# Preamble of a four-layer conditional residual kernel: the order of the w2 fetch, of the N1A product, of the small inputs and of the bias sums

### What is the reference?

```python
def reference(x, itok_B_0_7, bias, itok_B_0_3, itok_B_1_198, itok_B_0_6, L0_w, W_base, Wt, A, B_w, Wp, scaling, L2_w, W3, A3, Bm, scalings3):
    # L0: a 64x64 channel matrix and a bias, one of 8 per batch
    x = x + einsum('bct,bcd->bdt', x, L0_w[itok_B_0_7]) + bias[itok_B_0_7][:, :, None]
    # L1: W_base, and rank 16 behind Wt and Wp, one of 4 adapters per batch
    l = einsum('bsr,bor->bso', einsum('bsj,brj->bsr', x @ Wt.T, A[itok_B_0_3]), B_w[itok_B_0_3])
    x = x + x @ W_base.T + (l @ Wp.T) * scaling[itok_B_0_3][:, None, None]
    # L2: a 64x64 channel matrix, one of 200 per batch
    x = x + einsum('bct,bcd->bdt', x, L2_w[itok_B_1_198])
    # L3: W3, and rank 16, one of 8 adapters per batch
    xa = einsum('btd,brd->btr', x, A3[itok_B_0_6])
    x = x + x @ W3.T + einsum('btr,bor->bto', xa, Bm[itok_B_0_6]) * scalings3[itok_B_0_6][:, None, None]
    return x
```

### What was edited?

Sixteen rows of w2 (the first two groups) are gathered, stored and fetched first, and all 128 rows are gathered afterwards; their store to HBM moves behind the stores of the R table and the fetches of x for pairs 4 and 5. The product of W_base and A3 for `pg` reads W_base as loaded, and A3 is added to the result instead of the identity to W_base. The scales and the index columns come in one array, `w0t` is laid out by the host, and the picking matrix `qat` comes from a transposition in place of four products. The products of bias and w2 are summed on GpSimd, where VectorE summed them before. Some steps on ScalarE and VectorE change their order, and the last `g_low` stands ahead of the last but one output. The host side (the arrays' layouts) and renamed semaphores are left out here, as are the other seven calls of `add_prod`, all taken out, and the two sums into `beta_f` on VectorE.

```diff
+            sp.dma_start(small_sb[:, :], small).then_inc(loaded["small"], 16)
...
             sp.wait_ge(w2_plus_i, 1)
-            sp.dma_start(w2_batch[0:first, :], w2_rows[0:first, :]).then_inc(w2_first_stored, 16)
+            sp.dma_start(w2_batch[0:FIRST, :], w2_rows[0:FIRST, :]).then_inc(w2_first_stored, 16)
+            sp.wait_ge(w2_first_stored, 16)
+            for h in range(2):
+                fetch_w2(h, h)
             store_r_table(0, r_hi_ready, r_hi, q3_hi)
-            sp.wait_ge(w2_first_stored, 16)
-            fetch_w2(0, 0)
             store_r_table(1, r_lo_ready, r_lo, q3_lo)
-            fetch_w2(1, 1)
-            sp.dma_start(w2_batch[first:B, :], w2_rows[first:B, :]).then_inc(w2_stored, 16)
             for t in range(GP, GP + 2):
                 sp.wait_ge(x_ready, t - GP + 1)
                 fetch_x(t, t - GP)
+            sp.wait_ge(w2_plus_i, 2)
+            sp.dma_start(w2_batch[FIRST:B, :], w2_rows[FIRST:B, :]).then_inc(w2_stored, 16)
...
             pe.wait_ge(loaded["a3t"], 16)
-            pe.wait_ge(n1_ready, 1)
+            pe.wait_ge(loaded["wbase"], 16)
...
-            accumulate(bank[6][:, 0:128], both_q, lambda k: a3t_sb[:, k, :]).then_inc(qat_done, 1)
...
-            pe.wait_ge(qat_ready, 1)
+            pe.wait_ge(qa_rows_ready, 1)
+            nc.tensor.matmul(bank[5][0:E1 * RK, 128:256], qa_rows[:, :], ident[:, :], start=True, stop=True).then_inc(qat_done, 1)
...
             last.then_inc(pg_done, 1)
+
+            pe.wait_ge(n1_ready, 1)
...
             n13_product(0)
             n13_product(1)
-            n13_product(2)
             pe.wait_ge(ones_r_ready, 1)
             pe.wait_ge(pg_ready, 1)
+            pe.wait_ge(qat_ready, 1)
             accumulate(bank[5][:, 0:2 * RANKS], lambda k: ones_r[:, :], lambda k: pg[:, :, k, :]).then_inc(v_done, 1)
+            n13_product(2)
             pe.wait_ge(pg_f_ready, 2)
             channel_products(0, 0, 0)
             n13_product(3)
+            pe.wait_ge(pick_e_ready, 1)
+            nc.tensor.matmul(bank[4][:, 0:B], qat_sb[:, :], pick_e[0:64, :], start=True, stop=True).then_inc(picked_done, 1)
+            pe.wait_ge(n13_ready, 1)
+            z_product(0, 0, 0)
             channel_products(0, 0, 1)
-            pe.wait_ge(pick_e_ready, 1)
...
-                    if isinstance(h, int) and t == 0:
+                    if isinstance(h, int) and t == 1:
                         pe.wait_ge(beta_ready, 2)
...
-            act.dma_start(scale1_sb[:, :], scale1.to_broadcast([128, E1])).then_inc(loaded["scales"], 16)
-            act.dma_start(scale3_sb[:, :], scale3).then_inc(loaded["scales"], 16)
-            act.dma_start(cond_at[:, :], conditions).then_inc(loaded["cond"], 16)
-            act.dma_start(subj_at[:, :], subjects.rearrange("o b -> b o")).then_inc(loaded["subj_at"], 16)
-            act.dma_start(adapters_sb[:, :, :], adapters.to_broadcast([128, 2, B])).then_inc(loaded["adapters"], 16)
             act.dma_start(subj_i[:, :], subjects).then_inc(loaded["subjects"], 16)
             for copy in range(2):
-                act.dma_start(w0_f[64 * copy:64 * copy + 64, :, :], w0t.rearrange("s d c -> d s c")
-                              ).then_inc(loaded["w0"], 16)
+                act.dma_start(w0_f[64 * copy:64 * copy + 64, :, :], w0t).then_inc(loaded["w0"], 16)
+            act.dma_start(adapters_sb[:, :, :], adapters.to_broadcast([128, 2, B])).then_inc(loaded["adapters"], 16)
...
+            act.wait_ge(loaded["subjects"], 16)
+            first_subjects = [load_subjects(0, j) for j in range(GP)]
+            act.wait_ge(combo_ready, 1)
+            first_combos = [load_combos(t) for t in range(2)]
+            act.wait_ge(w0_f_ready, 1)
+            nc.scalar.copy(w0_table[:, :, :], w0_f).then_inc(w0_hi_ready, 1)
             act.wait_ge(q3_ready, 1)
             nc.scalar.copy(q3_hi, q3_sb).then_inc(r_hi_ready, 1)
             for ac in range(E3 // 2):
                 act.wait_ge(r_f_ready, ac + 1)
                 nc.scalar.copy(r_hi[:, ac, :], r_f[:, ac, :]).then_inc(r_hi_ready, 1)
+            x_high(0, 0, 1)
             act.wait_ge(pg_f_ready, 2)
             nc.scalar.copy(pg[:, 0, :, :], pg_f[:, :, :]).then_inc(pg_hi_ready, 1)
-            act.wait_ge(w0_f_ready, 1)
-            nc.scalar.copy(w0_table[:, :, :], w0_f).then_inc(w0_hi_ready, 1)
-            x_high(0, 0, 1)
+            act.wait_ge(w0_table_ready, 1)
+            for j in range(GP):
+                pair_w0(first_subjects[j], 0, j)
...
-            act.wait_ge(loaded["subjects"], 16)
-            act.wait_ge(w0_table_ready, 1)
-            for j in range(GP):
-                pair_w0(load_subjects(0, j), 0, j)
+            n13_high(0)
             w2_high(0, 0)
-            n13_high(0)
-            act.wait_ge(combo_ready, 1)
             act.wait_ge(u_table_ready, 4 * KT)
-            gather_u(load_combos(0), 0, 0)
+            gather_u(first_combos[0], 0, 0)
             n13_high(1)
             x_high(1, 1, 1)
             n13_high(2)
-            gather_u(load_combos(1), 1, 1)
-            for j in range(2):
-                pair_w0(load_subjects(1, j), 1, j)
+            gather_u(first_combos[1], 1, 1)
+            x_high(2, 2, 1)
             n13_high(3)
             z_swap(0, 0)
             l_high(0, 0)
-            for j in range(2, GP):
+            w2_high(1, 1)
+            for j in range(GP):
                 pair_w0(load_subjects(1, j), 1, j)
-            x_high(2, 2, 1)
-            w2_high(1, 1)
             act.wait_ge(sum_done, 1)
             nc.scalar.copy(sum_f, bank[7][:, :]).then_inc(sum_ready, 1)
...
-            dve.wait_ge(loaded["wbase"], 16)
-            for k in range(KT):
-                diag = slice(128 * k, 128 * k + 128)
-                last = nc.vector.tensor_tensor(wbase_sb[:, k, diag], wbase_sb[:, k, diag], ident[:, :], ALU.add)
-            last.then_inc(n1_ready, 1)
+            dve.wait_ge(w2_gathered, 16)
+            nc.vector.tensor_scalar(w2_rows[0:FIRST, 0:C * C:C + 1], w2_rows[0:FIRST, 0:C * C:C + 1], 1.0, None, ALU.add
+                                    ).then_inc(w2_plus_i, 1)
...
-            nc.vector.tensor_copy(pg_f[:, :, E1 * RK:], bank[4][:, :].rearrange("p (m r) -> p m r", m=KT)).then_inc(pg_f_ready, 1)
+            nc.vector.tensor_tensor(pg_f[:, :, E1 * RK:], bank[4][:, :].rearrange("p (m r) -> p m r", m=KT), a3t_sb, ALU.add
+                                    ).then_inc(pg_f_ready, 1)
...
-            dve.wait_ge(qat_done, 1)
-            nc.vector.tensor_copy(qat_sb[:, :], bank[6][:, 0:128]).then_inc(qat_ready, 1)
+            nc.vector.tensor_copy(qa_rows[:, :], bank[5][:, 0:64]).then_inc(qa_rows_ready, 1)
...
-            nc.vector.tensor_scalar(q3_sb, q3_sb, scale3_sb[:, 0:1], None, ALU.mult).then_inc(q3_ready, 1)
...
+            nc.vector.tensor_scalar(q3_sb, q3_sb, scale3_sb, None, ALU.mult).then_inc(q3_ready, 1)
+            for k in range(KT):
+                diag = slice(128 * k, 128 * k + 128)
+                last = nc.vector.tensor_tensor(wbase_sb[:, k, diag], wbase_sb[:, k, diag], ident[:, :], ALU.add)
+            last.then_inc(n1_ready, 1)
             dve.wait_ge(loaded["w0"], 32)
...
+            dve.wait_ge(qn_done, 1)
+            nc.vector.tensor_copy(qn_sb, bank[7][:, :]).then_inc(qn_ready, 1)
+            dve.wait_ge(qn_ready, 1)
+            for ac in range(E3 // 2):
+                dve.wait_ge(r_done, ac + 1)
+                nc.vector.tensor_tensor(r_f[:, ac, :], bank[ac][:, :], qn_sb, ALU.add).then_inc(r_f_ready, 1)
+            dve.wait_ge(r_hi_ready, 1)
+            minus_hi(q3_lo, q3_sb, q3_hi).then_inc(r_lo_ready, 1)
+            for ac in range(E3 // 2):
+                dve.wait_ge(r_hi_ready, ac + 2)
+                minus_hi(r_lo[:, ac, :], r_f[:, ac, :], r_hi[:, ac, :]).then_inc(r_lo_ready, 1)
+            dve.wait_ge(w2_gathered, 32)
+            nc.vector.tensor_scalar(w2_rows[:, 0:C * C:C + 1], w2_rows[:, 0:C * C:C + 1], 1.0, None, ALU.add).then_inc(w2_plus_i, 1)
+            dve.wait_ge(pg_done, 2)
+            nc.vector.tensor_copy(pg_f[:, :, 0:E1 * RK], bank[6][:, 0:256].rearrange("p (m r) -> p m r", m=KT)).then_inc(pg_f_ready, 1)
+            dve.wait_ge(w0_hi_ready, 1)
+            minus_hi(w0_table[64:128, :, :], w0_f[64:128, :, :], w0_table[64:128, :, :]).then_inc(w0_table_ready, 1)
+            dve.wait_ge(qat_done, 1)
+            nc.vector.tensor_copy(qat_sb[:, :], bank[5][0:E1 * RK, 128:256]).then_inc(qat_ready, 1)
             dve.wait_ge(pg_hi_ready, 1)
             dve.wait_ge(pg_f_ready, 2)
             minus_hi(pg[:, 1, :, :], pg_f[:, :, :], pg[:, 0, :, :]).then_inc(pg_ready, 1)
-            dve.wait_ge(w0_hi_ready, 1)
-            minus_hi(w0_table[64:128, :, :], w0_f[64:128, :, :], w0_table[64:128, :, :]).then_inc(w0_table_ready, 1)
...
-            def add_prod(chunk):
-                dve.wait_ge(prod_ready, chunk + 1)
-                nc.vector.reduce_sum(beta_part[:, :, chunk],
```

(111 more changed lines are left out.)

### What did one profiled run look like?

One profiled execution on the slowest core, in us unless ns is written; L12 is line 12 of the kernel. 1 busy time (PEld: TensorE's weight loads), 2 busy tenths in 40 slices (PEclk: granted clock), 3 DMA queues, 4 the chain that ended last, 5 costly groups with the idle time before them and its releaser, 6 DMA issues. The chain is left out here.

```text
span 361.8 us, 7660 instructions
## 1 busy us (share of the span) xinstructions
PE 341.0 (94%) x1608; PEld 275.5 (76%) x1608; DVE 254.9 (70%) x509; ACT 228.3 (63%) x631; POOL 176.8 (49%) x277
## 2 busy tenths in 40 slices
PE   6799669599999999999999999999999999999994
PEld 6756235488888888888888888888888888888882
DVE  2659776787777777777777777777777777777643
ACT  1023554577777777777777777777777777776640
POOL 1203243555555556555555565555555555555420
PEclk9899959899999999999999999999999999999999
DMA  7997924678888978988798888888888888886532
GB/s 200 392 355 187 355 85 130 164 207 251 245 247 247 253 241 234 257 252 240 228 263 253 242 235 255 238 251 235 256 238 252 233 260 234 256 241 197 172 121 88
DMA packets 55603, 84.00 MB, mean 232 GB/s; under 512 B 23953, under 2 KB 24338, under 8 KB 54946
## 3 DMA queue, kind: packets, MB, share of 16 engines
q1 hardware_dynamic: 48512, 64.51, 60.1%
q0 software_dynamic: 5296, 18.91, 17.4%
q10 hardware_dynamic: 1778, 0.40, 0.5%
HBM read 62.03 MB, written 21.76 MB: 232 GB/s over the span
## 5 line engine op out<-in xcount | busy, mean ns | idle before, releaser
L421 PE MATMUL bank<-n,x_hl 128*128 128x512 f32 x768 | 189.5, 395 | 0.0
L421 PEld LDWEIGHTS bank<-n,x_hl 128*128 128x128 f32 x768 | 140.3, 189 | 28.8
L885 POOL TENSOR_TENSOR zs<-zw 128x128 f32<-128x128 f32 x64 | 46.3, 724 | 111.2 <-DVE zw L716 111.1
L726 DVE SCALAR_TENSOR_TENSOR out_sb<-s_sb,beta_cols,bank 128x512 f32<-128x512 f32 x64 | 47.8, 747 | 65.8 <-issue 48.0
L861 POOL DMA_INDIRECT r_sb<-r_table,r_at x64 | 65.4, 1023 | 10.1 <-issue 3.7
L385 PE MATMUL bank<-g_hl,l_hl 128*128 128x512 f32 x192 | 54.5, 392 | 1.6 <-DVE g_hl L582 1.6
L472 ACT CAST w_b<-w_table 128x64 fp32r x128 | 25.4, 243 | 48.4 <-issue 48.3
L582 DVE TENSOR_TENSOR x_hl<-x_f,x_hl 128x512 fp32r<-128x512 f32 x64 | 49.6, 775 | 4.6 <-ACT x_hl L489 3.0
L502 ACT CAST g_hl<-bank 128x512 fp32r<-128x512 f32 x64 | 37.3, 582 | 16.0 <-PE bank L426 15.9
L466 ACT CAST u_sb<-u_table 128x256 fp32r x128 | 45.5, 402 | 0.5 <-issue 0.3
L582 DVE TENSOR_TENSOR g_hl<-bank,g_hl 128x512 fp32r<-128x512 f32 x64 | 43.8, 684 | 0.9 <-ACT g_hl L502 0.9
(11 more groups left out here) (104 smaller groups left out, 309.1 us busy)
## 6 DMA issues: line engine op xcount, KB each, us to landing
x_f<-xt SPq DMA_DIRECT2D x64, 256.0 KB, 2.9
s_sb<-sum_batch SPq DMA_DIRECT2D x128, 128.0 KB, 3.6
out<-out_sb SPq DMA_DIRECT2D x64, 256.0 KB, 3.2
w_f<-w_batch SPq DMA_DIRECT2D x32, 128.0 KB
r_table<-r_sb SPq DMA_DIRECT2D x2, 1024.0 KB, 5.8
w_batch<-w_rows SPq DMA_DIRECT2D x1, 1792.0 KB, 10.6
u_table<-wpt SPq DMA_DIRECT2D x2, 512.0 KB, 6.4
wbase_sb<-wbase SPq DMA_DIRECT2D x1, 1024.0 KB, 9.5
```

The source lines that it names most:

```text
L421: nc.tensor.matmul(g_ps[even][:, :], x_hl[j][:, k, xp, :], n13[:, k, np_, :], start=(k == 0 and xp == 0 and np_ == 0), stop=False)
L726: nc.vector.scalar_tensor_tensor(out_sb[slot], s_sb[slot][:, :], beta_cols[:, bass.ds(t, 1)], out_ps[even][:, :], ALU.mult, ALU.add).then_ ...
L885: nc.gpsimd.tensor_tensor(zs[even][:, :], zw[even][:, 0:128], zw[even][:, 128:256], ALU.add).then_inc(zs_ready, 1)
```

### What were the times without the change?

| | |
|---|---|
| time before, median of 3 | 364.38 us (363.13 to 364.73) |
| profiled execution | 363.89 us, its span 361.8 us |
| TensorE matmul busy | 341.0 us, 94% |
| VectorE, ScalarE, GpSimd busy | 254.9, 228.3, 176.8 us |
| TensorE busy from 0 to 10, 10 to 20, 20 to 30, 30 to 40 us | 7.23, 7.94, 10.00, 10.00 us |
| TensorE busy from 40 to 50, 50 to 60, 60 to 70, 70 to 80 us | 3.49, 9.50, 6.08, 10.00 us |
| TensorE busy from 80 to 340 us | 260.00 us |
| granted clock from 40 to 50, 50 to 60, 60 to 70 us | 0.70, 0.79, 0.89 |

### What did the forecast say?

TensorE runs gapless from about 70 us to the end of the groups, so delays to the first groups move the end equally. Gains of 11.5 less 3.5 of costs make 8 us: 356.4 us, range 351.5 to 361.5.

### Did it help?

New time over old: 0.9978, so close to no change.

| | before | after |
|---|---|---|
| median of 20 runs each, same chip | 363.71 us | 363.05 us |
| ratio, 95% interval | | 0.9978 (0.9967 to 0.9988) |
| profiled execution, its span | 363.89, 361.8 us | 363.8, 362.1 us |
| first block of N13 starts on TensorE | 30.72 us | 32.30 us |
| first channel product starts | 48.45 us | 51.85 us |

The kernel became 0.2% faster, where 8 us (2.2%) had been forecast. The stations in the table, read from the two timelines, show the path: later at every station but one, and the very end a little shorter. They are one execution each, and the one after, at 363.8 us, is the longest of its twenty, so small differences between the two timelines mean little.

The account below looks back on a forecast made before the run.

Parts of the forecast that it names:

- The wait for w2 shrinks by 5 us, and the clock loss of 2.7 us behind it goes: TensorE's preamble: 6.51 us wait for split w2 falls to about 1.5; 2.7 us lost to lower clock after idle goes.
- w2 comes late because all of it is gathered before its first rows are stored and fetched: Preamble: the reason given for TensorE's 6.51 us wait for the split w2; sixteen rows going first was to shorten it.
- The added GpSimd sums and the late bulk store cost about 0.5 us: Charge against the change: bias sums added on GpSimd and the later bulk store together cost about 0.5 us.
- The wait for z nearly goes, minus 3.5 us: TensorE's preamble: 3.92 us wait for z nearly goes, minus 3.5, as VectorE loses eight sums of about 1 us.
- The small gather costs 2 us: VectorE waits for the small gather ahead of work freeing N3; it lands near 17 us, much is slack, 2 us charged.
- The full gather holds back the tables by 1 us: Preamble: full gather, issued near 23 us, lands near 36 and holds back the low-rank tables by 1 us.
- The swap at the end saves 0.3 us: Very end of the kernel: swapping two VectorE steps may save 0.3 us.
- The strongest way to slower, a late full gather: Full gather lands past 45 us; tables, w2 split and z follow 9 us later, about 367 us; slower overall 0.07.

### Why was the prediction wrong?

The main cause of the small result is that the bias sums, moved to GpSimd, run beside VectorE's copies into the low-rank table and stretch them from 0.42 us each to 1.26 us (median), 8.52 us in all; the split of w2, TensorE's wait for it and the slow product behind all stand after these copies. With six of the eight chunks of these products and sums left out the kernel took 356.55 us where the changed one took 363.05.

- **"The wait for w2 shrinks by 5 us, and the clock loss of 2.7 us behind it goes": this is where it failed.** w2 came early, as said (diagonal at 17.8 us, not 28.5), but the forecast took VectorE as free at the old speed. The wait was 6.90 us, against 6.51 before, and the 8 matmuls behind it took 6.12 us against 6.19. The granted clock of TensorE from 50 to 60 us was 0.62 of full speed, 0.79 before. Without the six chunks the wait was 1.68 us and the product took 3.60 us. With the sums put back on VectorE and the rest of the change kept, the wait was 1.97 us, but the product still took 5.29 us. So the term for the wait was about right for a kernel without the sums on GpSimd, and the term for the clock was not.
- **"w2 comes late because all of it is gathered before its first rows are stored and fetched": the reason was wrong too.** In the trace of the kernel before, the last packet of the fetch of the first group of w2 ends at 37.3 us. ScalarE rounds it at 46.96 us, 9.7 us later, because it works through the table copies and then four pairs of W0 copies:

```profile
36.13 4.25 ACT L525 CAST u_table<-pg 128x512 fp32r<-128x512 f32 x8
40.28 0.39 ACT L472 CAST w_b<-w_table 128x64 fp32r x2
41.21 0.40 ACT L472 CAST w_b<-w_table 128x64 fp32r x2 [0.54 <-issue]
43.89 0.39 ACT L472 CAST w_b<-w_table 128x64 fp32r x2 [2.29 <-issue]
46.67 0.39 ACT L472 CAST w_b<-w_table 128x64 fp32r x2 [2.38 <-issue]
46.96 0.61 ACT L479 CAST w_b<-w_f 128x512 fp32r<-128x512 f32 x1
```

  The gaps marked issue hold no wait that the profile shows; there the kernel reads the indices of the next pair into registers. The change reads these indices earlier and puts the copies ahead of the table:

```profile
38.90 1.27 ACT L474 CAST w_b<-w_table 128x64 fp32r x8 [0.68 <-DVE w_table L584]
40.52 4.26 ACT L534 CAST u_table<-pg 128x512 fp32r<-128x512 f32 x8 [0.35 <-DVE pg L584]
```

  So the traces point to this new order on ScalarE, and not to the early gather, as the source of the shorter wait in the kernels without the sums on GpSimd. No run changed one of the two without the other.
- **"The added GpSimd sums and the late bulk store cost about 0.5 us": the mis-sized term.** It counted GpSimd's own time and not what it does to VectorE. With six of the eight chunks left out the kernel was 6.5 us faster. The forecast also booked only a gain for VectorE, eight sums of about 1 us less; the copies alone took back 5.7 us of it. In the third pair, waits of 0.99 and 0.45 us were new. The first was for a VectorE result behind two subtractions that took 1.64 and 1.51 us beside GpSimd's last product and addition (0.28 and 0.93 us before), the second for beta from GpSimd.
- **"The wait for z nearly goes, minus 3.5 us": right in size, not worth as much.** It went from 3.92 to 0.83 us, but on a chain that started x times N13 2.6 us later; the first z product moved by 0.5 us only. In the changed kernel ScalarE rounded this z at 67.16 us although its mask was done at 62.05, because all eight W0 copies of the next group stood between the two, where the kernel before had four. Without the six chunks, moving four of those copies back to where they were made the kernel about 2 us faster.
- **"The small gather costs 2 us": about right.** VectorE waited 6.55 us for it, most of it slack, and N13 began 1.6 us later.
- **"The full gather holds back the tables by 1 us": too small.** VectorE waited 4.68 us for it and copied the last factors at 36.93 us, where it had done so at 33.34. Even with the six chunks left out the copies into the table began at 39.20 us, 1.8 us later than the 37.40 us of the kernel before.
- **"The swap at the end saves 0.3 us": more.** TensorE's last wait fell from 1.59 to 0.81 us.
- **The strongest way to slower, a late full gather:** it did not come, the rows were there at 36.8 us. The loss took the same road, through VectorE's order and the split of w2, from another source.

The parts do not add up, and this is the lesson of the case. The move of the sums alone, in the kernel before, gave a ratio of 0.9962; all the rest without it, 0.9887; both together 0.9978. So 1.3% (0.38 and 1.13, less 0.22), 4.7 us, is lost where they meet; the intervals leave about 0.5% to either side of it. In the kernel before, GpSimd paused after two products until VectorE had summed them, and that handshake kept it silent during the copies. To start GpSimd's sums after the tables is no way out: with the same work moved there, the copies took 0.42 us and the wait for w2 0.48 us, but TensorE waited 8.70 us for z and the kernel took 363.27 us.

The Trainium skill, page "SBUF — State Buffer", section "SBUF: two separate sides", says that VectorE and GpSimd share one pair of SBUF ports as an exclusive lock, held for a whole instruction, and names VectorE's fast copies and its instructions with two SBUF inputs as those that need it. The traces agree: a copy of 0.42 us takes about one GpSimd instruction of 1.3 us, a subtraction with two SBUF inputs 1.42 to 1.78 us in place of 0.69, and one that reads PSUM stays at 0.68 us. That the lock is the mechanism was not tested by itself.

What stays open: what the early gather is worth by itself, why the reads of the indices took over 2 us twice, why the third pair loses more than its two waits, and how much of the 2.0 us of the W0 copies would show in the changed kernel itself, where z waited only 0.83 us.

### What carries over to other kernels?

Before moving work from VectorE to GpSimd, look at what VectorE does in the same microseconds: SBUF-only instructions there can become two or three times as long, so the price is paid by the other engine and by whatever stands behind it in program order. Before fetching something earlier, look at what the engine that reads it does when it lands: here w2 lay ready for 9.7 us. A handshake that looks like a loss (22 us of GpSimd waiting for VectorE) may be what keeps the two apart. When a change has several parts, forecast each meeting of them: with the sums left on VectorE this one took 1.1% off the time in place of 0.2%.

### What did the runs show of the hardware?

Under back-to-back GpSimd work, VectorE's slowdown goes by operands, not by engine load: SBUF to SBUF copies 0.42 to 1.26 us (median), SBUF subtractions 0.69 to as much as 1.78 us, PSUM subtractions unchanged at 0.68 us. GpSimd can be held up too: six additions of 128x512 that began while one of VectorE's SBUF subtractions or additions ran took 1.59 to 1.89 us. Those that began just before such a subtraction took 1.27 to 1.30 us beside it, about what they take with VectorE quiet (1.26 and 1.29 us). A pair of W0 copies on ScalarE whose place is read from a register took 0.39 us. Ahead of it came 0.8 us of issue each in the kernel after (62 to 67 us, DMA engines 0 to 14% busy from 62 us on), but 2.29 and 2.38 us twice in the kernel before (41 to 47 us, 96 to 98% busy from 42 to 46 us). Whether the DMA traffic is the reason was not tested.
